# Dispatches, buffers, a weight load and a residual moved at the seam between a convolution mixer and its mixture of experts

**Profile.** How to read it: one execution, slowest core, us unless ns; L and a number is a source line. 1 busy time by engine, 2 the same in 40 slices (tenths; PEclk the granted TensorE clock), 3 DMA queues, 4 the chain that set the end, 5 groups by cost and what they waited for, 6 DMA issues and landing times.

```text
span 379.3 us, 7340 instructions
## 1 busy us (share of the span) xinstructions
PE 320.2 (84%) x2167; PEld 269.6 (71%) x2167; DVE 236.4 (62%) x729; ACT 170.8 (45%) x347; POOL 226.0 (60%) x257
## 2 busy tenths in 40 slices
PE   1799999996189999889529999988999999999930
PEld 0566666622058887768418989988999999999920
DVE  2487666445265469998937678786645445456844
ACT  2355554422122444328305544445544555447833
POOL 3477444130295863888887467257777777764650
PEclk9999999999589999999958999999999999999975
DMA  7991000003622324905032313133432232328425
GB/s 213 311 219 47 3 0 0 2 1 76 150 56 57 73 56 153 295 31 194 30 84 62 90 49 100 47 84 92 114 91 85 78 87 84 91 71 300 175 102 194
DMA packets 26074, 38.38 MB, mean 101 GB/s; under 512 B 5508, under 2 KB 16280, under 8 KB 25512
## 3 DMA queue, kind: packets, MB, share of 16 engines
q1 hardware_dynamic: 20408, 28.64, 27.2%
q0 software_dynamic: 4320, 8.92, 7.1%
q10 hardware_dynamic: 1312, 0.40, 0.4%
HBM read 22.16 MB, written 12.60 MB: 92 GB/s over the span
## 4 chain that ended last, share of the span: by engine, by line
PE 66%; DVE 10%; POOL 8%; DMA 7%; issue 4%; ACT 2%; SPq 1%; ACTq 0%; POOLq 0%; DVEq 0%
PE psum L1130 18%; PE psum L1114 11%; PE psum L916 9%; PE psum L1107 5%; POOL xs_dram L653 4%; PE psum L905 3%; PE psum L1010 3%; PE psum L896 3%; PE psum L983 3%; POOL shared L638 2%; PE psum L1099 2%; DMA T<-in_x 2%; PE psum L1022 2%; PE psum L928 1%; DMA xs_dram<-images,idx_dispatch 1%
## 5 line engine op out<-in xcount | busy, mean ns | idle before, releaser
L683 POOL DMA_INDIRECT y_dram<-spec,idx_scatter x71 | 69.4, 977 | 29.4 <-issue 17.7
L653 POOL DMA_INDIRECT xs_dram<-images,idx_dispatch x64 | 67.1, 1049 | 32.6 <-issue 18.2
L1130 PE MATMUL psum<-RS,xgt_hl 128*128 x142 | 51.7, 364 | 5.1 <-DVE shared L1537 4.4
L832 ACT ACTIVATE shared<-psum 128x384 f32<-128x384 f32 x71 | 34.3, 488 | 42.9 <-PE psum L1130 42.8
L1537 DVE TENSOR_TENSOR shared<-shared,psum 128x384 f32<-128x384 f32 x71 | 38.0, 552 | 21.3 <-ACT shared L832 20.9
L1130 PE MATMUL psum<-w_hi,xgt_hl 128*128 x142 | 48.6, 342 | 0.0
L1130 PE MATMUL psum<-w_lo,xgt_hl 128*128 x142 | 37.5, 345 | 0.0
L1543 DVE COPY spec<-psum 128x256 f32<-128x256 f32 (+1 forms) x36 | 15.1, 420 | 32.3 <-PE psum L1099 28.4
L580 POOL TENSOR_TENSOR buf<-star 128x512 f32<-128x512 f32 (+1 forms) x8 | 10.2, 1269 | 41.7 <-DVE star L1193 41.7
L983 PE MATMUL psum<-RS,coef 128*128 128x512 f32 x48 | 20.8, 509 | 14.9 <-DMA RS<-r_dram 11.7
L916 PE MATMUL psum<-xp_s,sp 128*64 128x256 f32 x288 | 32.9, 381 | 0.0
(11 more groups left out here) (203 smaller groups left out, 676.5 us busy)
## 6 DMA issues: line engine op xcount, KB each, us to landing
shared<-xs_dram SPq DMA_DIRECT2D x71, 65.0 KB, 1.9
star<-in_w SPq DMA_DIRECT2D x2, 1536.0 KB, 9.0
rw<-spec SPq DMA_DIRECT2D x8, 256.0 KB, 3.6
turned_b<-spec SPq DMA_DIRECT2D x8, 256.0 KB, 4.1
images<-y_dram SPq DMA_DIRECT2D x8, 256.0 KB, 4.5
out<-T SPq DMA_DIRECT2D x8, 256.0 KB, 2.0
spec<-in_w SPq DMA_DIRECT2D x1, 1536.0 KB, 6.4
shared<-in_sp_even SPq DMA_DIRECT2D x1, 1280.0 KB, 14.2
```

The costliest lines, as they stand in the source:

```text
L653: pool.indirect_dma_start(xs_dram, bass.IndirectOffsetOnAxis(ap=idx_dispatch[:, b, k, t:t + 1], axis=0), XR[:, 2 * b + t // 4, t % 4, :], ...
L683: pool.indirect_dma_start(y_dram, bass.IndirectOffsetOnAxis(ap=idx_scatter[:, j:j + 1], axis=0), yo[:, b * P:b * P + P], None).then_inc(S[ ...
L832: act.activation(silu[j % 2], p_h1[j % 2][:, 0:HID], ACT.Silu).then_inc(S["f_silu"], 1)
L1130: mm = pe.matmul(h[:, 0:HID], xgt[j // 2 % 2][xs][:, j % 2 * P:j % 2 * P + P], w_hl[ws][:, cols], start=(n == 0), stop=(n == 2))
```

**Timings so far.**

- time, median of 3 runs: 379.2 us (378.7 to 380.52)
- profiled execution, span: 379.3 us
- TensorE busy: 320.2 us (84%)
- VectorE busy: 236.4 us (62%)
- ScalarE busy: 170.8 us (45%)
- GpSimd busy: 226.0 us (60%)
- mean granted TensorE clock: 0.951 of full
- chain that ended last, by engine: PE 66%; DVE 10%; POOL 8%; DMA 7%; issue 4%

**Computes.**

```python
x = x + conv_ref(ln_c(x))       # below
t = to_tokens(x)                # 4096 tokens of 128
t = t + ffn_ref(ln_t(t))        # below

def conv_ref(x):
    routeing = softmax(mean(conv1x1(relu(conv1x1(relu(conv1x1(x)))))))
    spatial_routeing = softmax(mean(conv3x3(relu(conv3x3(x)))))
    xp = star_scale * square(relu(x @ w_pw1.T)) + star_bias
    xf = rfft2(xp)
    xs = irfft2(xf * (routeing @ complex_weights))
    out = xp * (spatial_routeing @ spatial_weights) + xs
    return out @ w_pw2.T

def ffn_ref(x):
    weights, indices = top_k(x @ gate_w.T, 2); weights = softmax(weights)
    for e in range(8):
        h = silu(x @ w1[e].T) * (x @ w3[e].T)       # 128 -> 384
        out = out + combine[:, e:e+1] * (h @ w2[e].T)
```

**Modification.** GpSimd issues three dispatches of batch 0 in its phase 4, ahead of the statistics of the fourth pair (index 3); four come in phase 5 as before, and eight instead of eleven are left for the end. The number of dispatches is the same. The tile buffers are laid out so that the area which `xg` covers holds buffers of u = 0 alone, and the first loads wait for 14 instead of 16 transposed halves. The load of w2 is issued behind the first eight tile loads. TensorE waits for the last pair's residual in step 1 instead of ahead of step 0, and VectorE computes that residual behind the low parts of the first two steps' tokens.

```diff
         vb = area(shared[:, :], 0)
         sw_c, prod, cross = ([vb(512), vb(512)] for _ in range(3))
-        u_c, y_c = ([[vb(512), vb(512)] for _ in range(2)] for _ in range(2))
+        u_c, y_c = zip(*[([vb(512), vb(512)], [vb(512), vb(512)]) for _ in range(2)])
@@ sync
+            first_of_round(0)
+            sp.wait_ge(S["b_vt"], 2 * PAIRS - 2)
+            for j in range(BUFS):
+                load(j)
             sp.wait_ge(S["b_cross"], 2 * PAIRS)
             sp.dma_start(w2s, io["w2"]).then_inc(S["w2_in"], 16)
-            first_of_round(0)
-            sp.wait_ge(S["b_vt"], 2 * PAIRS)
-            for j in range(BUFS):
-                load(j)
@@ gpsimd
             def phase_b(i, u):
                 if i + 1 < LATE:
                     spatial(i + 1, 1 - u)
-                if i == 5:
-                    dispatch(4)
+                if i in (4, 5):
+                    dispatch(i - 1)
                 if i > 0:
                     inv_std_tokens(i - 1, 1 - u)
@@
             inv_std_tokens(PAIRS - 1, 1)
-            dispatch(11)
+            dispatch(8)
@@ tensor
             pe.wait_ge(S["b_logit"], PAIRS - 2)
-            pe.wait_ge(S["b_t"], PAIRS)
             pe.reg_load(word_reg, tile_experts[0:1, 0:1])
             for p in range(STEPS + 2):
                 if p < STEPS:
                     for j in tiles(p):
                         hidden(j)
+                if p == 1:
+                    pe.wait_ge(S["b_t"], PAIRS)
                 if 1 <= p < STEPS + 1:
                     turn(p - 1)
@@ vector
             for i in range(PAIRS):
                 phase_b(i, i % 2)
-            residual(PAIRS - 1, 1)
@@
             for q in range(2):
                 x_low(q).then_inc(S["f_dve"], 1)
+            residual(PAIRS - 1, 1)
             table_numbers(1)
```

**After the run.** Run time went up by 0.54%.

The changed kernel takes 382.6 us (median of 20 runs, 381.17 to 388.27). The kernel before, measured again beside it, takes 380.79 us (378.15 to 384.64). The ratio is 1.0054, 95% interval 1.0029 to 1.0078: slower by half a per cent. The profiled execution of the changed kernel has a span of 379.4 us against 379.3 before. It is the fastest of the 20 (381.17 us), so its span hides the loss; the two traces are compared by stretches. (Time and span differ by 1.77 us there; with the same difference the profile of the kernel before is of an execution of about 381.1 us, an estimate, which is no faster than its median.)

A forecast was written before the change was run, and what follows sets the result against it. GpSimd was taken to set the pace where the change acts. The sixteenth dispatch was to gain about 2 us (+3.2 - 5), the late residual to give back up to 0.5: net about -1.5 us, 377.7 us, range 375.0 to 380.8.

The forecast's parts named there:

- GpSimd sets the pace at the seam: Where the change acts, GpSimd works without rest from 151.65 through statistics, spectral sums and dispatches, and bounds the kernel.
- The places come late and the sum slips by 6 to 7 us: VectorE finishes the places near 154.8; GpSimd idles some 3 us longer; statistics and spectral sum run 6 to 7 us later.
- The sixteenth dispatch, the last that the first expert tiles wait for, ends about 188 and gains 2 us: On GpSimd, it ends about 188, before the weight split slows any: +3.2 - 5 = about -2 us.
- the slow ones would fall on later dispatches: The two dispatches slowed beside VectorE's weight split, 5 us in excess, would become ones for later rounds' tiles.
- Then the split ends near 195, the first expert matmul starts near 197 instead of 198.3, and the late residual gives back up to 0.5 us: VectorE's weight split moves to about 188 to 195; TensorE's experts start about 197; residual costs up to 0.5 us.
- The slow dispatches cost 5 us in the kernel before: The fifteenth and sixteenth took 3.51 and 3.41 us, others 0.96, beside VectorE's split: 5 us in excess.
- the -5: Term in the sixteenth dispatch's sum, in us: the excess of the two slow dispatches, which would leave its path.
- The late residual costs, by delaying the first gate products: VectorE's last residual, 2 us, behind the first two tiles and ahead of the second round's table, gives back up to 0.5 us.
- The w2 load costs nothing, and the buffer release is not what the loads wait for: The later w2 load has about 15 us before its use, costing nothing; the loads do not wait for the earlier buffer release.
- Less of the work at half clock: TensorE's idle gap ahead of the experts, 7.85 us, gets shorter, so less may run at half clock; no size given.
- The way to the other side that was named: VectorE slips 7 us, split catches sixteenth dispatch, experts near 200, residual delays gates: about 381.5 us; slower by over 0.5%: 0.17.

**Why the prediction was wrong.**

The forecast was 377.7 us, 0.4% faster than 379.2, within 375.0 to 380.8. The kernel took 382.6 us, 0.54% slower than the 380.79 us measured beside it, by a ratio between 1.0029 and 1.0078. Below, "behind the statistics" counts from the moment when VectorE aggregates the fourth pair's statistics (151.11 us in the profile before, 151.27 in that of the changed kernel), and a dispatch is one indirect DMA issued by GpSimd.

**Main cause.** Three dispatches were moved ahead of the fourth pair's statistics on GpSimd and of the spectral sum that follows them. With this move alone the kernel took 385.49 us against 380.15, 1.43% slower. With it undone in the changed kernel it took 380.62 us, ratio 1.0031 (0.9991 to 1.0071), not to be told from the kernel before, though the interval reaches to the changed kernel's 1.0054 as well. GpSimd waits 6.59 us for VectorE's places, 2.6 us longer than it waited for the statistics before, then spends 3.8 us on the dispatches, and VectorE and TensorE stand idle for 6.17 and 5.14 us until the sum and the token scales come. The weight split, the last long work of VectorE ahead of the experts, begins 37.8 us behind the statistics instead of 31.0, and from there VectorE holds the experts back.

**GpSimd sets the pace at the seam.** Right for the kernel before. After the change it is VectorE: its share of the chain that ended last is 15% instead of 10%, and that chain runs through the places and tables, the split, the residual and the second round's table.

**The places come late and the sum slips by 6 to 7 us.** Right: it slipped by 6.4 us behind the statistics. The wait on the places cost 2.6 us, not 3.2: with GpSimd idle the cast that ends them took 0.17 us instead of 1.05.

**The sixteenth dispatch, the last that the first expert tiles wait for, ends about 188 and gains 2 us.** Right: it ended at 188.04 instead of 190.32. Its start stood still (35.81 us behind the statistics against 35.80: +2.6 for the wait, -2.55 for the fifteenth dispatch, which took 3.51 us before and 0.96 after), and the sixteenth itself took 0.96 instead of 3.41 us. It landed only 0.7 us earlier in this trace, since it took 4.0 us from start to landing. In three other kernels with the early dispatches it took 2.3 to 2.4 us; why was not found. That the slow ones would fall on later dispatches did not come true in this trace: those beside the split took 0.96 to 1.50 us.

**Then the split ends near 195, the first expert matmul starts near 197 instead of 198.3, and the late residual gives back up to 0.5 us. This is the step that failed: it let the slip of VectorE's chain stay hidden behind the gain of the sixteenth dispatch.** The split moved by 7.0 us, from 182.1 to 189.5 us to 189.1 to 196.5 us; the forecast had moved it by 6. The first expert matmul started at 198.18, 0.1 us earlier instead of 1.3, and the first gate product at 203.09 instead of 201.27, 1.8 us later, where the forecast had it some 0.8 us earlier. VectorE was the bound: where the late residual was kept, the first expert matmul came 1.7 us behind the split's end (45.2 and 46.9 us behind the statistics in the changed kernel, 45.9 and 47.6 with ten filler matmuls in the gap), and where the residual stood between them, 3.6 us behind it (45.3 and 48.9, with the dispatches alone and with the residual put back). The gain at the sixteenth did not count: with the residual put back in the changed kernel the sixteenth landed 2.4 us earlier than in the profile before, and the first expert matmul started 1.8 us later.

**The slow dispatches cost 5 us in the kernel before.** This term of the sum, the -5, was read from one profile and taken as given. Two traces with the old place of the dispatches do not have it: with the late residual alone the fifteenth and sixteenth took 0.96 and 1.06 us and the first expert matmul came 42.47 us behind the statistics, and with the dispatches undone in the changed kernel they took 1.00 and 1.50 us and it came at 43.01, against 47.15 in the profile before. Against such an execution the early dispatches gain nothing at the sixteenth: it starts 2.4 to 2.6 us later. With the residual late in both, the first expert matmul comes 3.9 us later (46.91 against 43.01), and TensorE's matmul behind the last round's table, near 232 us, 3.95 us later. The measured times of these two kernels differ by less (ratios 1.0054 and 1.0031 to the kernel before). How often the kernel before runs in the one way or the other was not measured.

**The late residual costs, by delaying the first gate products.** It did not cost but help. With it put back in the changed kernel, the kernel took 385.46 us against 379.83 (1.0144), and the first expert matmul started at 48.91 instead of 46.91 us, because VectorE is now the bound and the residual would stand between the split and the first low part of the tokens. It showed no cost in the kernel before either: alone, 1.001 (0.9976 to 1.0043). Without it the change would have lost 1.4%.

**The w2 load costs nothing, and the buffer release is not what the loads wait for.** The kernel with both changed, the residual late and the dispatches in their old place was not measurably slower. The release is what the loads wait for once the dispatches are early: with the early dispatches alone the first tile load was issued 40.83 us behind the statistics, when the last transposed half was ready, and with the new layout and w2 load added 38.90 us behind them. The first expert matmul came at 48.91 in both.

**Less of the work at half clock.** Right at the gap ahead of the experts: the wait of 7.85 us is gone and the granted clock in 195 to 200 us is 0.88 instead of 0.50. But the new gap of 5.14 us was followed by a granted clock of 0.66 in 160 to 165 us, where it had been 1.00. The Trainium skill, TensorE: Matmul & The Clock Gate, under "What's actually happening", has an idle TensorE drop to 1.2 GHz; the trace behind the gap agrees. All three kernels with this gap unfilled that were profiled show the fall (0.66 to 0.81) and none of the other five. The second fall, 0.67 in 175 to 180 us, cannot be put down to the change: with the dispatches in their old place two traces have 0.66 and 0.71 in 170 to 175 us. What the half clock costs stays open. With the gap filled by five matmuls the clock stayed at 1.00 and the split ended 4.0 us earlier, but in the execution that was profiled it then met the fifteenth and sixteenth dispatch, which took 3.85 and 3.40 us, and the kernel took 385.59 us (median).

**The way to the other side that was named** was a full slip of VectorE by 7 us, a split that still catches the sixteenth dispatch, a first expert matmul near 200, a late residual that delays the gate products, and 381.5 us. The full slip and the later gate products came; the sixteenth was not caught and the matmul came at 198.2.

Open: the traces do not add up to the measured losses. At the matmul near 232 us the changed kernel is 0.45 us behind the profile before, while it loses 1.8 us; the late residual is worth 0.9%, 3.4 us, while the traces with and without it differ by 1.4 us there. A further 1.4 to 1.6 us lie in one stretch at half clock near 260 us. The profiles of the kernels with the dispatches alone and with the residual put back have it and that of the changed kernel has not, but that of the kernel with the dispatches undone has it too, so it is not shown to belong to the loss.

**What to carry to other kernels.**

Before work is moved ahead on an engine, look at when its input is ready and at who waits for what now stands behind it: here the dispatches had an input 2.6 us late, and two other engines waited for the sum behind them. When a gain is booked on one path, ask which path arrives last once the other has slipped: the sixteenth dispatch landed up to 2.4 us earlier and the experts started no earlier, because VectorE came later. When a stretch holds slowed instructions, ask in how many executions they are slow; one profile showed a collision that two others of nearly the same kernel did not. Work that is free in one engine's gap should be placed anew once that gap closes: the same late residual was worth nothing before and 0.9% after.

**What the runs showed of the hardware.**

A dispatch by GpSimd beside VectorE's runs of six subtractions (both inputs in SBUF) either took about its usual time (0.96 to 1.50 us) or was held until 0.83 to 0.84 us behind the end of the run: 3.51 and 3.41 us in the kernel before, 3.85 and 3.40 us in the one with five filler matmuls. The Trainium skill, SBUF — State Buffer, under "Who interferes with whom", has such a VectorE instruction contend with GpSimd instructions that read SBUF, and infers that it leaves the writing of descriptors alone. The four held dispatches speak against that inference, the others do not; what decides between the two was not found.

The other way round, the last cast of the places took 1.05 us beside GpSimd's sum and 0.17 us with GpSimd idle.

TensorE's clock also fell where it had only 1.44 us of idle time just before: 0.67 in 175 to 180 us of the changed kernel. Behind a wait of 1.77 us at the same place of the program it stayed at 1.00 in the kernel before and fell to 0.66 with the late residual alone. And the same gap of 2.45 to 2.47 us near 255 to 261 us was followed in some executions by a stretch at half clock and in others not: the time from that gap's end to the next wait was 9.29 us in the kernels before and after, and 10.86 us with the dispatches alone.
